# A transformer kernel of five stages: weight quantisation moved into the first projection, expert rows that carry weight and token, paired sums of denominators

### Which function is being tuned?

```python
x = x + L0_attn(layernorm(x))     # 16 heads of 8, softmax attention
x = x + L0_ffn(layernorm(x))      # fp4_quant_dequant of inputs and weights, silu(gate) * up, down
x = x + L1_attn(layernorm(x))     # rotary, causal numerators; denominators from scores without rotary
x = x + L1_ffn(layernorm(x))      # 8 experts, top 2, capacity 512 tokens for each expert and choice
...
attn_num = exp(q_rot @ k_rot.T / sqrt(8)); attn_den = exp(q @ k.T / sqrt(8)).sum(-1)   # all 1024 keys
...
for k in range(2):                                    # first and second choice
    y = dispatch(xf, top_experts[:, k], w1, w2, 512)  # gelu(xe @ w1[e]) @ w2[e], scattered to the tokens
    out = out + y * expert_weights[:, k][:, None]
```

### What was edited?

Three edits, independent of each other.

*Quantisation.* `quantise_down` and `quantise_wide` are gone from the softmax stage. In the first projection, `quantise_some(dve, u)` is called at the end of VectorE's pass for unit u and issues two of the twenty instructions behind each of the units 2 to 11: units 2 to 6 for the 352 elements, 7 to 11 for the 768.

*Expert rows.* A row of `tokens_taken` grows from 128 to 131 floats: the two weights of the token and its number stand behind its values. The router copies the weights there, POOL numbers the tokens once. Slots without a token must hold a number out of range, so the feed-forward stage fills `tokens_taken` with zeros and 1e9 in the last column, at POOL's end of that stage; early in it, POOL writes zeros over two tables `tokens_made0` and `tokens_made1`, by token. In the expert stage all weights are loaded ahead and stay; eight buffers hold rows; VectorE multiplies a group's result by the weight as it copies it out of PSUM; POOL scatters it by token with four indirect DMAs a group, from four buffers. The tables are then read back in four plain loads each, and VectorE adds each piece to `X`: the first choice's behind the results of groups 12 to 15, the second choice's at the end. Loops on the engines are written out.

*Denominators.* The sum of 1024 exponentials becomes one instruction that adds the two halves of 512 (written over the first half) and sums the result.

```diff
 class FfnWeights:
+    def quantise_some(self, dve, u):
+        if u < 2:
+            return
+        if u == 2:
+            self.steps = Chain(dve, self.s_wd)
+            dve.wait_ge(self.s_w, 80)
+        part, i = (u - 2) // 5, (u - 2) % 5
+        if part > 1:
+            return
+        ch = self.steps
+        v, amax, rs, magic = self.operands(part)
+        if i == 0:
+            if part:
+                dve.wait_ge(self.s_wq, 1)
+            ch.link(dve.tensor_reduce(amax, v, AX.X, ALU.max, apply_absolute_value=True))
+            ch.link(dve.tensor_scalar(amax, amax, 1.0 / 6.0, 1e-12, ALU.mult, ALU.max))
+        elif i == 1:
+            ch.link(dve.reciprocal(rs, amax))
+            ch.link(dve.tensor_scalar(rs, rs, NUDGE, None, ALU.mult))
+        elif i == 2:
+            ch.link(dve.tensor_tensor(v, v, bc(rs, QB), ALU.mult))
+            ch.link(dve.tensor_scalar(magic.bitcast(I32), v.bitcast(I32), EXP_BITS, None, ALU.bitwise_and))
+        elif i == 3:
+            ch.link(dve.tensor_scalar(magic, magic, 1.0, HALF_MAGIC, ALU.max, ALU.mult))
+            ch.link(dve.tensor_tensor(v, v, magic, ALU.add))
+        else:
+            ch.link(dve.tensor_tensor(v, v, magic, ALU.subtract))
+            dve.tensor_tensor(v, v, bc(amax, QB), ALU.mult).then_inc(self.s_wq, 1)
...
                 if u >= 1:
                     take_rest(u - 1)
+                if fw is not None:
+                    fw.quantise_some(dve, u)
...
             dve.memset(psO[:, :], 0.0).then_inc(s_oz, 1)
-            fw.quantise_down(dve)
-            fw.quantise_wide(dve)
...
-                        dve.tensor_reduce(den[:, at:at + 1], ex[y % EX][:, :, :], AX.XY, ALU.add).then_inc(s_ds, 1)
+                        two = ex[y % EX]
+                        dve.tensor_tensor_reduce(two[:, 0, :], two[:, 0, :], two[:, 1, :], 1.0, 0.0, ALU.add, ALU.add,
+                                                 den[:, at:at + 1]).then_inc(s_ds, 1)
...
-            rows = p.taken.rearrange("(a p b) d -> a p (b d)", a=4, p=P)
-            for i in range(4):
-                pool.dma_start(rows[i, :, :], zeros[:, :]).then_inc(s_zs, 16)
+            flat = zeros[:, :, :].rearrange("p b d -> p (b d)")
+            for k in range(2):
+                rows = p.made[k].rearrange("(a p b) d -> a p (b d)", a=2, p=P)
+                for i in range(2):
+                    pool.dma_start(rows[i, :, :], flat[:, 0:TOK // (2 * P) * D]).then_inc(s_zs, 16)
...
             pool.wait_ge(s_zs, 64)
+            pool.memset(zeros[:, :, WHO:ROW], 1.0e9).then_inc(s_zm, 1)
+            pool.wait_ge(s_zm, 2)
+            rows = p.taken.rearrange("(a p b) d -> a p (b d)", a=4, p=P)
+            for i in range(4):
+                pool.dma_start(rows[i, :, :], flat).then_inc(s_zs, 16)
+            pool.wait_ge(s_zs, 128)
...
+            ch.inc(pool.iota(xn[:, :, WHO].bitcast(I32), pattern=[[P, T]], base=0, channel_multiplier=1))
...
+                ch.inc(dve.tensor_copy(xn[:, h * TH:(h + 1) * TH, D:WHO], best[:, h, :, 0:2]))
...
             send_choice(p, pool, xn, slots, 1, range(0, T), s_sent[1])
-            pool.memset(back[:, :, :, :], 0.0).then_inc(s_cl, 1)
...
-                    pool.indirect_dma_start(back[:, k, t, :], None, p.made[0:(k + 1) * E * CAP, :],
-                                            bass.IndirectOffsetOnAxis(ap=slots[:, k, t:t + 1], axis=0),
...
+            for s in range(NS):
+                pool.wait_ge(s_yk, s + 1)
+                who = xe[s % LOADS][:, :, WHO:ROW].bitcast(U32)
+                for t in range(TC):
+                    pool.indirect_dma_start(p.made[s // E][:, :], bass.IndirectOffsetOnAxis(ap=who[:, t, :], axis=0),
+                                            ye[s % KEPT][:, t, :], None, bounds_check=TOK - 1, oob_is_err=False
+                                            ).then_inc(s_sc[s % KEPT], 16)
...
+            for e in range(E):
+                sp.dma_start(a[:, e, :], w1[e, :, :]).then_inc(s_we[share[e]], 16)
+                sp.dma_start(w[:, e, :, :], w2[e, :, :].rearrange("(f q) d -> q f d", q=P)).then_inc(s_we[share[e]], 16)
...
+            for s in range(LOADS, NS):
+                sp.wait_ge(s_t, s - LOADS + 1)
+                sp.wait_ge(s_sc[s % KEPT], ROWS * ((s - LOADS) // KEPT + 1))
+                tokens(s)
+            for k in range(2):
+                all_scattered(k)
+                mv = p.made[k].rearrange("(t p) d -> p t d", p=P)
+                for b in range(B):
+                    if k:
+                        sp.wait_ge(s_x, b + 2)
+                    sp.dma_start(back[:, b * TB:(b + 1) * TB, :], mv[:, b * TB:(b + 1) * TB, :]).then_inc(s_bk[b], 16)
...
+                if s >= KEPT:
+                    dve.wait_ge(s_sc[s % KEPT], ROWS * (s // KEPT))
+                at = D + s // E
+                dve.tensor_tensor(ye[s % KEPT][:, :, :], psY[s % 2][:, :].rearrange("p (t d) -> p t d", d=D),
+                                  xe[s % LOADS][:, :, at:at + 1].broadcast_to([P, TC, D]), ALU.mult).then_inc(s_yk, 1)
...
+                dve.tensor_tensor(xs, xs, back[:, b * TB:(b + 1) * TB, :], ALU.add).then_inc(s_x, 1)
```

More of the change, by code:

```diff
@@ L39 @@
 SLOTS = 2 * E * CAP
+ROW = D + 3
+WHO = D + 2
 EPS = 1e-5
@@ L80, in __init__ @@
         self.kr = nc.dram_tensor("k_rot_parts", [PARTS, B * D, N], BF16, kind="Internal").ap()
-        self.taken = nc.dram_tensor("tokens_taken", [SLOTS, D], F32, kind="Internal").ap()
-        self.made = nc.dram_tensor("tokens_made", [SLOTS, D], F32, kind="Internal").ap()
+        self.taken = nc.dram_tensor("tokens_taken", [SLOTS, ROW], F32, kind="Internal").ap()
+        self.made = [nc.dram_tensor(f"tokens_made{k}", [TOK, D], F32, kind="Internal").ap() for k in range(2)]
 class FfnWeights:
@@ L1585, in _, with expert_phase @@
                 dve.tensor_copy(slots[:, :, h * TH:(h + 1) * TH], pos[:, h, :, :]).then_inc(s_slot, 1)
-                ch.inc(dve.tensor_copy(weights[:, :, h * TH:(h + 1) * TH],
-                                       best[:, h, :, 0:2].rearrange("p t k -> p k t")))
-def expert_phase(p, xn, slots, weights, s_sent, w1, w2, bias, out):
+def expert_phase(p, xn, slots, s_sent, w1, w2, bias, out):
     nc = p.nc
     NS = 2 * E
+    LOADS = E
+    KEPT = 4
+    SHARES = (1, 1, 2, 4)
+    share = [i for i, n in enumerate(SHARES) for _ in range(n)]
     with ExitStack() as c:
@@ L1679, in _ @@
-            for e in range(2):
-                widening(e, e)
-                narrowing(e, e)
-            sp.wait_ge(s_sent[0], 16 * T)
-            tokens(0, 0)
-            tokens(1, 1)
-            tokens(0, 2, 1)
-            widening(0, 2, 2)
-            with sp.Fori(1, E // 2 - 1) as i:
-                for st in range(2):
-                    step(st, i * 2 + st, i * 2 + st, i * 2 + (st + 1))
-            step(0, E - 2, E - 2, E - 1)
-            sp.wait_ge(s_sent[1], 16 * T)
-            step(1, E - 1, E - 1, 0)
@@ L1695, in _ @@
-            with sp.Fori(0, E // 2 - 1) as i:
-                for st in range(2):
-                    step(st, i * 2 + (E + st), i * 2 + st, i * 2 + (st + 1))
-            step(0, NS - 2, E - 2, E - 1)
-            step(1, NS - 1, E - 1, None)
-            store(0, NS - 2)
-            store(1, NS - 1)
-            ov = out.rearrange("b (t p) d -> p (b t) d", p=P)
+            for e in range(E):
+                sp.dma_start(a[:, e, :], w1[e, :, :]).then_inc(s_we[share[e]], 16)
+                sp.dma_start(w[:, e, :, :], w2[e, :, :].rearrange("(f q) d -> q f d", q=P)).then_inc(s_we[share[e]], 16)
@@ new lines, in tokens, with all_scattered @@
+            def tokens(s):
+                sp.dma_start(xe[s % LOADS][:, :, :], p.taken[s * CAP:(s + 1) * CAP, :].rearrange("(t q) d -> q t d", q=P)
+                             ).then_inc(s_xl[s % LOADS], 16)
+            def all_scattered(k):
+                for i in range(KEPT):
+                    sp.wait_ge(s_sc[i], ROWS * (E // KEPT) * (k + 1))
+            sp.wait_ge(s_sent[0], 16 * T)
+            for s in range(LOADS):
+                tokens(s)
+            sp.wait_ge(s_sent[1], 16 * T)
@@ L1757, in _ @@
-            hidden(1, NS - 1, NS // 2)
-            down(0, NS - 2, NS // 2)
-            down(1, NS - 1, NS // 2)
+            turn(0)
+            turn(1)
+            hidden(0)
+            for s in range(NS):
+                if s + 2 < NS:
+                    turn(s + 2)
+                if s + 1 < NS:
+                    hidden(s + 1)
+                down(s)
         @block.scalar
         def _(act):
-            act.sem_inc(s_g, 2)
-            def gelu(st, s, first=False):
-                if not first:
+            for s in range(NS):
+                if s >= 2:
@@ L1775, in _, with keep_x @@
[L1775 to L1777 removed]
         @block.vector
         def _(dve):
[L1781 removed]
+            def keep_x(s):
                 dve.wait_ge(s_t, s + 1)
[L1783 removed]
+                if s >= 2:
                     dve.wait_ge(s_h, s * 2 - 2)
```

(31 more changed lines are left out.)

162 lines of the change are left out of this document (51 added, 111 removed).

### What does the profiler show before the change?

The page is one execution under the profiler, slowest core; times in us unless marked ns, Lnnn a source line. Parts: engine busy times, 40 slices in busy tenths (PEclk is TensorE's granted clock), DMA queues, the critical chain, the costliest instruction groups (busy, mean ns, idle before and its releaser), DMA issues. The chain is left out here.

```text
span 2177.1 us, 33018 instructions
## 1 busy us (share of the span) xinstructions
PE 1711.1 (79%) x12968; PEld 645.7 (30%) x12968; DVE 1648.9 (76%) x2114; ACT 1481.0 (68%) x2167; POOL 296.7 (14%) x267
## 2 busy tenths in 40 slices
PE   5279999999999995676768888888888888643990
PEld 3012222222222221454322222222222222542760
DVE  4799999999999964997668888888888888661122
ACT  4148777877787785332469999999999999211220
POOL 3300000000000001441420000000000000027456
PEclk9579999999999998897989999999999999956995
DMA  4200000000000001001431111111111110003552
GB/s 141 90 2 23 32 35 26 24 25 34 34 24 23 27 2 78 1 0 38 177 123 50 44 48 57 56 56 48 44 51 56 56 56 2 4 14 104 162 144 76
DMA packets 75013, 113.45 MB, mean 52 GB/s; under 512 B 7600, under 2 KB 60794, under 8 KB 69744
## 3 DMA queue, kind: packets, MB, share of 16 engines
q1 hardware_dynamic: 70192, 99.06, 12.9%
q0 software_dynamic: 4672, 12.36, 1.7%
HBM read 77.68 MB, written 33.55 MB: 51 GB/s over the span
## 5 line engine op out<-in xcount | busy, mean ns | idle before, releaser
L1042 DVE TENSOR_REDUCE den<-exps 128x1 f32<-128x1024 f32 x512 | 603.2, 1215 | 124.8 <-ACT exps L1017 124.5
L757 ACT ACTIVATE probs<-psS 128x512 f32<-128x512 f32 x1024 | 556.4, 596 | 204.5 <-PE psS L661 203.1
L778 DVE TENSOR_REDUCE max_of_halves<-psM 128x2 f32<-128x1024 f32 x512 | 617.3, 1222 | 45.5 <-PE psM L630 16.0
L1017 ACT ACTIVATE exps<-cpsS 128x1024 f32<-128x1024 f32 x512 | 526.0, 1115 | 0.0
L949 PE MATMUL cpsS<-rotary_stack 128*128 128x512 bf16 x1024 | 298.4, 384 | 74.1 <-ACT exps L1017 64.9
L681 PE MATMUL psO<-probs,plain_v 128*9 128x256 f32 x4096 | 316.9, 381 | 4.9 <-issue 2.2
L1019 ACT ACTIVATE cprobs<-cpsS 128x1024 f32<-128x1024 f32 x256 | 285.8, 1116 | 5.7 <-PE cpsO L983 3.5
L630 PE MATMUL psM<-plain_top 64*128 64x512 bf16 x1024 | 211.8, 394 | 56.3 <-DVE max_of_halves L778 40.1
L932 PE MATMUL cpsS<-rotary_stack 128*128 128x512 bf16 (+3 forms) x768 | 194.8, 330 | 61.4 <-ACT cprobs L1019 49.8
L661 PE MATMUL psS<-plain_top 64*128 64x512 bf16 x1024 | 213.1, 387 | 7.4 <-issue 6.1
L661 PE MATMUL psS<-plain_rest 64*128 64x512 bf16 x1024 | 207.2, 377 | 0.0
(11 more groups left out here) (207 smaller groups left out, 1776.9 us busy)
## 6 DMA issues: line engine op xcount, KB each, us to landing
rotary_stack<-q_parts SPq DMA_DIRECT2D x48, 192.0 KB
rotary_stack<-k_parts SPq DMA_DIRECT2D x48, 192.0 KB
rotary_stack<-q_rot_parts SPq DMA_DIRECT2D x48, 192.0 KB
rotary_stack<-k_rot_parts SPq DMA_DIRECT2D x48, 192.0 KB
e_w<-in_L_ffn_w SPq DMA_DIRECT2D x32, 256.0 KB, 2.9
q_parts<-p_part SPq DMA_DIRECT2D x16, 384.0 KB, 4.4
k_parts<-p_part SPq DMA_DIRECT2D x16, 384.0 KB, 3.6
plain_top<-q_parts SPq DMA_DIRECT2D x64, 96.0 KB
```

Source lines behind the costliest of these rows:

```text
L757: act.activation(pr[n % SLOTS_P][:, h, :], psS[u % RING][:, :], ACT.Exp, scale=SCALE).then_inc(s_e, 1)
L778: dve.tensor_reduce(mh[g % 2][:, :, hh, t, kh:kh + 1].rearrange("p e o -> p (e o)"), psM[n % 2][:, :, :], AX.X, ALU.max).then_inc(s_r, 1)
L1017: act.activation(ex[y % EX][:, :, :], psS[n % 3][:, :, :], ACT.Exp, scale=SCALE).then_inc(s_e, 1)
L1042: dve.tensor_reduce(den[:, at:at + 1], ex[y % EX][:, :, :], AX.XY, ALU.add).then_inc(s_ds, 1)
```

### How fast was the old version?

| | us |
|---|---|
| runs shown | 2180.16, 2379.6, 2179.07 |
| median of the three runs | 2180.16 |
| profiled execution | 2178.85 |
| its span, first to last instruction | 2177.1 |
| busy in the span: TensorE, VectorE, ScalarE, POOL | 1711.1, 1648.9, 1481.0, 296.7 |

### Did it help?

Faster: a run takes 2.0% less time than it did.

The changed kernel took **2137.29 us** (median of 8 runs, 2136.23 to 2139.36) beside 2179.99 for the kernel before (8 runs): ratio 0.9803, 95% interval 0.9792 to 0.9814, 42.7 us less. One of the eight runs of before took 2379.6 us and is left out of the ratio. The forecast was 2140.5, its range 2131 to 2153.

The account below looks back on a forecast made before the run. It took ScalarE to bound the causal attention, a third of the span, with TensorE busy 121 of 153 us in the expert stage. Terms of -17.4 + 1.9 + 5.8 - 0.6 + 0.5 - 29.8 = -39.6 gave 2140.5 us, range 2131 to 2153.

Parts of the forecast that it names:

- Quantising leaves the softmax stage: Start of the softmax stage: VectorE reads the first maximum at 71.65 instead of 89.05 us, -17.4 us.
- Quantising enters the first projection: First projection: waits beside POOL's subtraction make unit 5's store and SP's loads late, +1.9 us; later units have room.
- The fills: End of the feed-forward: filling the tokens' table is waited for with nothing left to hide it, +5.8 us.
- Paired sums: Causal stage: sums of 0.7 to 0.9 us leave its pace unchanged; VectorE only ends sooner behind the last group, -0.6 us.
- Router and groups: Router and expert groups: one more tiny copy and longer rows for the first group, +0.5 us as an estimate.
- The tail: After the last expert result: last scatters, read-back and stores at 291 GB/s end at 2147.3 instead of 2177.1, -29.8 us.
- short tail: Rival at the kernel's end: transfers overlap and POOL isn't held up, 4.8 us less there, 2134.7 us in all; chance 0.21.
- tight units: Rival in the first projection: SP's slack doesn't cover VectorE, quantising costs 10.2 instead of 1.9 us, 2148.8 in all; chance 0.10.
- slow pair sum: Rival in the causal stage: from 1.42 us a sum VectorE sets the pace; at 1.56, 72 us more, 2212; chance 0.07.

### Why the prediction came out as it did

**Quantising leaves the softmax stage (-17.4).** From the stage's own first instruction to the first maximum it was 18.64 us before (70.41 to 89.05) and is 1.19 now (71.09 to 72.28): -17.45.

**Quantising enters the first projection (+1.9).** In this execution +0.8 (the projection starts 0.1 sooner and the softmax stage's zeros 0.7 later). Over the eight profiles with the quantising behind units 2 to 11 those zeros start at 71.1 to 71.9, in the three without it at 70.0 to 70.4: +1.5 by the means. The mechanism was as written, a late unit 5 and with it SP's loads, shown by moving the work behind it. The waits were larger than 0.32 each (the eight instructions of units 2 to 5 took 5.9 us instead of the 5.1 of the forecast) and the loads moved less (1.2). The rule of the Trainium skill weighed there ("GPSIMD Engine Reference", section 1, Specifications) holds in the new place: with POOL's subtraction beside it a tensor_tensor with two SBUF inputs takes 1.43 instead of 0.52. Under POOL's memsets it had not waited, so in this kernel it matters what POOL does. One row suggests that it also matters who starts first: the 768-element L149 starts at 46.23, 0.24 us ahead of a subtraction, and takes the 0.96 that it took before, while that subtraction takes 1.73 instead of 1.16.

**The fills (+5.8).** +5.1 (5.3 between statistics and projection, 0.2 before). The longest of the four landings was 10.4 us instead of the 11.1 of the earlier trace rows; the view of the fills' line has it:

```profile
DMA to landing us min/median/max: 4.4/7.4/10.4
```

**Paired sums (-0.6).** The causal stage took 744.7 to 745.1 us in the three profiles with the old sums and 743.9 to 744.5 in the nine that have the new ones and keep the stage's pace: -0.6 by the means, -0.2 in the profiled execution. The duration, 0.69 and 0.08 for the read-out, lies in the 0.7 to 0.9 that was taken. The half throughput that the Trainium skill states for a scalar-tensor-tensor with two such sources ("Vector Engine (DVE) Microarchitecture Reference", section 7, Points that are easy to get wrong) doesn't show in this instruction, which took the time of a tensor_tensor of 512; the read-out is there, at 0.08. The profile lists it as a custom instruction, not as a scalar-tensor-tensor, so no run here tests the page's sentence on its own instruction.

**Router and groups (+0.5).** The merge's reciprocal to the first result: 147.7 us before (1862.2 to 2009.9), 148.3 after (1853.5 to 2001.8). TensorE's groups kept their 7.44, and the backlog of scatters held nothing up.

**The tail (-29.8).** This is the term that was mis-sized: it measured **-34.1**, close to its own low bound of -34.6. The new tail was 25.0 us where 29.4 were forecast (2117.9 to 2147.3). Of these 4.4 us, 0.9 came from the scatters (landed 9.7 us after the last result where 10.6 was reckoned) and 3.5 from the transfers: 15.3 us from there to the end instead of 18.8. The forecast took the 291 GB/s of one lone store for all 4.2 MB; with several pieces on the way the DMA engines move 347. That is 12.1 us instead of 14.4, or 2.3 of the 3.5. The other 1.2 lie around the data, 3.2 us instead of 4.4: the stores are issued while reads still run. So in the tail the rival "short tail" got 4.4 of its 4.8 us: it was right about the transfers, and not about POOL, which the add did hold up by 1.0.

**What the sum left out.** With its terms as measured, the profiled execution should have come out at -17.45 + 0.8 + 5.1 - 0.2 + 0.6 - 34.1 = -45.3; it shows -42.1. Against the median of 2179.99 the -45.3 would be 2134.7, the short tail's figure and not the forecast's. The rest lies where the change touches nothing: the softmax stage lost 0.7 behind its first group, the feed-forward's last add comes 0.4 later, the second projection took 2.1 more. That the time came out 3.2 us from the forecast, about half-way to the short tail's 2134.7, is owed to these losses, which no term forecast: they hid the larger part of the tail's error, and that is luck. (The forecast's bounds add up to -47.3 and -27.1, which is 2133 and 2153; its 2132 and 2154 are a little wide.) One of the losses goes with the clock that TensorE was granted, of its levels 1.2 GHz (0.50) and 2.4 GHz (1.00). Behind the softmax stage's first group it rises to 1.00 later than before. The table by stretch, at nearly the same distance from the first maximum, before and after:

```profile
136.00:140.00 4.00, 4.00 (x43) 0.99 (x41) 3.76 (x4) 3.36 (x8) 0.00 (x0) 1.00 0.00 0
```

```profile
119.40:123.40 4.00, 4.00 (x35) 0.92 (x33) 3.52 (x3) 2.58 (x5) 0.00 (x0) 0.78 0.00 0
```

TensorE is busy in all of either, and makes 35 matmuls instead of 43. The feed-forward's 0.4 doesn't go with the clock: from its first to its last gate the mean over stretches of 5 us was 0.902 before and 0.919 after. Over the thirteen profiles the clock does show there: from the first gate to the last add the stage took 131.7 to 132.1 us at 0.902 to 0.921, and 132.4 to 132.8 at 0.864 to 0.880. For the second projection no such tie was found, and its scatter stays open.

Of the other rivals, tight units fell, as VectorE's lateness costs the projection 1.5 us and not 10, and the slow pair sum, as a sum takes 0.77, far from 1.42.

### What carries over to other kernels?

Price the end of a kernel by the data of the whole stretch at the rate that several overlapping transfers reach, not by that of a lone one, and ask which pieces can be on the way at once. Work that is put into idle time should stand behind the point from which another engine sets the pace: ahead of it the same work cost 1.5 us, behind it nothing. A fill that a stage's end must wait for belongs to the stage's start, with a buffer of its own: 4.6 to 5.1 us here.

### What was not expected of the hardware?

- A scatter by POOL that is issued beside an add of two SBUF tiles on VectorE takes 1.99 us instead of 0.98, though the add lasts only 1.22.
- Records of VectorE's consecutive instructions overlap: a reduction recorded with 1.21 us has the next one start 1.13 after it. A pace that is summed up from durations comes out too long by that.
- Rows of 4 KB instead of 512 bytes raise the read rate only from 347 to 381 GB/s, with the DMA engines' share at 1.00 instead of 1.15.
- Stages that the change doesn't touch differ by up to 2.7 us between executions, the second projection from 106.2 to 108.9: single microseconds are to be read from one stage's starts, not from the total.
